# Layer 1 of a CIN tower: four full blocks through three rounded passes in place of two exact and two rounded ones

## The chip, the cores and the metric

The kernel is one program on one core of a Trainium2 chip. The metric is device time in microseconds (us), the median of the runs of a kernel. Five engines work side by side and meet only at semaphores: TensorE (PE in the rows; its weight loads are PEld), VectorE (DVE), ScalarE (ACT), GpSimd (POOL) and SyncE (SP), which issues DMAs.

## The reference

32 embedding rows of width 32 are gathered for each of 1024 samples; two layers of products of features (CIN) are formed, summed over the width, and go with 16 dense values into a small MLP.

```
e = stack([tbl_f[ids[:, f]] for f in range(32)], axis=1)      # 1024 x 32 x 32
x0 = prev = e
for W in (filter_0, filter_1):                                # 1024 x 128 and 4096 x 128
    z = einsum('bhd,bmd->bhmd', x0, prev).reshape(b, h * m, d)
    prev = relu(einsum('bpd,pn->bnd', z, W[0]))               # 128 maps
    outs.append(prev)
h = concat([sum(concat(outs, axis=1), axis=-1), dense_ctx], axis=1)
h = relu(h @ W_top1 + b_top1); h = relu(h @ W_top2 + b_top2); y = h @ W_top3
```

## The kernel before

**Groups.** The work is cut into 64 groups (`GROUPS`), each 128 samples by 4 of the 32 width positions, 512 columns (`COLS`). A group has eight steps (`STEPS`), four for each half of it (a "duo"). In every step TensorE does four fills of layer 2, of three matmuls each (`fill`, L849 to L851: low maps by high filter, high by low, high by high; a float32 value is split into a rounded part, "high", and its rest, "low", so that three rounded products stand for one exact one). Two of the fills (S) go to ScalarE, which scales them out of PSUM (L521, eight operations a step), two (V) to VectorE, which multiplies and adds them (L701, eight a step). At the end of each duo GpSimd folds the scaled tiles (L384 three times, L390), then issues two gathers of embedding rows (L370, until those are used up).

**Layer 1, one group ahead.** While group G runs, the maps of group G+1 are made. VectorE multiplies the pairs of features in two halves (`make_pairs`, L642, after steps 0 and 2); the pairs are five blocks of 128 rows, four full ones (t = 0 to 3) and a last one, half of whose rows are copies. `ROUNDED = 2` says from which full block on the rounded way is used. Blocks 0 and 1 are contracted in full float32 (`contract`, L777). For blocks 2 and 3 ScalarE rounds the pairs in two halves (`round_pairs`, L485, after step 3, each half `128 x 2 x 256`), and the last block (`take_last`, L493); VectorE subtracts the rounded pairs from the pairs (`take_rests`, L648, after step 3, 1536 columns: two full blocks and the last). TensorE then does three matmuls for each rounded block (`contract_rounded`: low filter by rounded, high filter by rounded, L790 and L791; high filter by rests, L794) and one for the last block (L772).

**Order.** Each engine's order is written out by hand: constants name the step behind which a piece stands (`FULL_AFTER` 4: the two exact blocks; `HIGH_AFTER` and `RESTS_AFTER` 5: the rounded ones; `LAST_CONTRACT_AFTER` 6; `ROUND_AFTER` and `REST_AFTER` 3). After step 6 ScalarE takes the sum (L467, relu and rounding), and VectorE makes its rest (`split_maps`, L654); TensorE's next group begins with a wait for it:

```
pe.wait_ge(maps_low_ready, G + 1)
```

**Coupling waits.** ScalarE's first scaling of a duo waits for `folded`: GpSimd's fold of the same duo one group back. VectorE's first operation of a duo waits for `fill_scaled`: ScalarE's whole first step of that duo. TensorE's V fills of a step wait for VectorE's step two back (`chain_added`). GpSimd's fold of a duo waits for VectorE's last operation on it. In step 5 VectorE also adds up the totals of the group before (`pool_total`, L672 and L676, and `pool_group`, L684).

Of the kernel before, what the change touches and what calls it, by code (L numbers as in the profile page):

```python
# [26 lines left out]
BATCH, FIELDS, WIDTH, MAPS = 1024, 32, 32, 128  # L27
DENSE, HID1, HID2 = 16, 512, 256
P = 128
BATCH_TILES = BATCH // P  # L30
TILES = 4
# [4 lines left out]
BLOCKS = 5  # L36
# [17 lines left out]

PAIRS_AFTER = [0, 2]

ROUNDED = 2
FULL_AFTER, HIGH_AFTER, RESTS_AFTER, LAST_CONTRACT_AFTER = 4, 5, 5, 6
REPEAT_AFTER = [0, 2]
LAST_COPIES, ROUND_AFTER, REST_AFTER = 3, 3, 3  # L60

# [30 lines left out]
def dlrm_tower(nc, dense, ids, tables, w_top1, b_top1, w_top2, b_top2, w_top3, filter0, filter1, out):  # L92
# [3 lines left out]
    with ExitStack() as ctx:  # L96
        def sb(name, shape, dt=fp32):
            return ctx.enter_context(nc.sbuf_tensor(name, shape, dt))
# [6 lines left out]


        identity = sb("identity", [P, P])
        filter0_sum = sb("filter0_sum", [P, BLOCKS, MAPS])
        filter1_full = sb("filter1_full", [P, FIELDS * MAPS])
        filter1_high = sb("filter1_high", [P, FIELDS * MAPS], fp32r)  # L110
        filter1_low = sb("filter1_low", [P, FIELDS * MAPS], fp32r)
# [8 lines left out]
        fields = sb("fields", [P, 2, TILES, FIELDS])  # L120
        early = sb("early", [P, FIELDS, TILES])
        early_t = sb("early_t", [P, P])

        twice = sb("twice", [P, TILES, 2 * FIELDS])

        repeated = sb("repeated", [P, 2, COLS])

        pairs = sb("pairs", [P, 2, BLOCKS, COLS])
# [2 lines left out]

        rounded = sb("rounded", [P, BLOCKS - ROUNDED, COLS], fp32r)
        rests = sb("rests", [P, BLOCKS - ROUNDED, COLS], fp32r)
        last_high, last_pairs = rounded[:, FULL - ROUNDED, :], rests[:, FULL - ROUNDED, :]
        filter0_high = sb("filter0_high", [P, FULL - ROUNDED, MAPS], fp32r)
        filter0_low = sb("filter0_low", [P, FULL - ROUNDED, MAPS], fp32r)
        last_mask = sb("last_mask", [P, 2])
# [4 lines left out]

        scaled = sb("scaled", [P, 2, 2, S_FILLS * COLS])
        total = sb("total", [P, 2, COLS])
        pooled0_wide = sb("pooled0_wide", [P, BATCH_TILES * COLS])

        pooled0 = pooled0_wide[:, :].rearrange("p (t c) -> p t c", t=BATCH_TILES)[:, :, 0:P]
# [271 lines left out]
        def _(act):  # L419
            act.wait_ge(filter1_loaded, 16)  # L420
            for n, bank in enumerate(all_banks):
# [7 lines left out]
            act.wait_ge(filter0_ready, 1)  # L429
            nc.scalar.activation(filter0_high[:, :, :], filter0_sum[:, ROUNDED:FULL, :],  # L430
                                 ACT.Copy).then_inc(filter0_rounded, 1)
# [540 lines left out]
```

## Time and profile before

| | |
|---|---|
| median of 3 runs | 1750.13 us (1750.08 to 1750.32) |
| profiled execution, its own time | 1750.55 us |
| its span, first to last instruction | 1748.8 us |
| TensorE busy | 1697.0 us, 97% |
| VectorE busy | 1554.5 us, 89% |
| GpSimd busy | 1500.4 us, 86% |
| ScalarE busy | 1363.3 us, 78% |
| granted TensorE clock | 1.000 |

Busy shares are means over the span. Of the span some 68 us come ahead of group 0's layer 2 and some 57 us from the start of the last group on; between lie 63 groups, which repeat one pattern of about 26 us. So a group's pattern is read once, and multiplied by 63. Matmuls are pipelined: the length of one record is longer than the distance from one start to the next, and the distance is what counts.

### The profile page before, as it was taken

Reading aid. Unit: us, or ns where it says so; the run is one execution under the profiler, and the core shown is the slowest. Engines: PE = TensorE matmul, PEld = TensorE weight load, DVE = VectorE, ACT = ScalarE, POOL = GpSimd, SP = SyncE. Lnnn points to the kernel's source line nnn. Section 1 sums busy time; section 2 is a strip of 40 time slices with the busy share of each in tenths; the row PEclk is TensorE's granted clock in tenths of the full one; section 3 lists DMA queues with packets and bytes.
Section 4 is the critical chain, followed back from the end, with each engine's and each line's share of the span. In section 5 each row is a group of like instructions: output and inputs, shape, how many; then the busy total and the mean of one; then the engine's idle time right before and its main releaser. Section 6 shows DMA issues by size and latency. Waiting matters only on the chain.

```text
span 1748.8 us, 35120 instructions
## 1 busy us (share of the span) xinstructions
PE 1697.0 (97%) x7037; PEld 1310.8 (75%) x7037; DVE 1554.5 (89%) x4780; ACT 1363.3 (78%) x4706; POOL 1500.4 (86%) x791
## 2 busy tenths in 40 slices
PE   0899999999999999999999999999999999999999
PEld 0577777777777777777777777777777777777774
DVE  3689999999999999999999999999999999999983
ACT  2487888887888888888788888888878878888884
POOL 7498999989989899998998999989899887777774
PEclk9999999999999999999999999999999999999999
DMA  4212212221221221221122122122122212212200
GB/s 101 86 45 79 80 52 70 80 67 55 80 81 43 79 80 45 78 80 61 61 80 73 50 81 81 44 78 80 53 69 80 70 52 78 78 42 75 78 1 1
DMA packets 87283, 115.80 MB, mean 66 GB/s; under 512 B 15752, under 2 KB 37576, under 8 KB 87257
## 3 DMA queue, kind: packets, MB, share of 16 engines
q1 hardware_dynamic: 78777, 110.80, 19.8%
q0 software_dynamic: 8192, 4.21, 1.6%
q10 hardware_dynamic: 288, 0.52, 0.1%
q14 instruction: 20, 0.16, 0.0%
q8 instruction: 6, 0.10, 0.0%
HBM read 107.22 MB, written 8.26 MB: 66 GB/s over the span
## 4 chain that ended last, share of the span: by engine, by line
PE 97%; SPq 2%; DMA 0%; DVE 0%; issue 0%; ACT 0%
PE inner L851 27%; PE inner L849 27%; PE inner L850 27%; PE maps_sum L777 6%; PE maps_sum L790 2%; PE maps_sum L794 2%; PE maps_sum L791 2%; SPq L252 1%; PE maps_sum L772 1%; PE inner L919 1%; PE inner L831 1%; PE inner L912 0%; PE inner L907 0%; PE maps_sum L761 0%; SPq L257 0%; DMA dense_in<-in_dense_ctx 0%
## 5 line engine op out<-in xcount | busy, mean ns | idle before, releaser
L521 ACT ACTIVATE scaled<-inner,fields 128x128 f32<-128x128 f32 x4096 | 1113.8, 383 | 279.8 <-PE inner L851 255.8
L384 POOL TENSOR_TENSOR scaled<-scaled 128x2048 f32<-128x2048 f32 (+2 forms) x384 | 1149.4, 2993 | 144.1 <-DVE scaled L701 121.2
L701 DVE SCALAR_TENSOR_TENSOR scaled<-inner,fields,scaled 128x128 f32<-128x128 f32 x4096 | 1129.8, 341 | 115.1 <-PE inner L851 82.4
L849 PE MATMUL inner<-filter_high,maps_low 128*128 128x512 f32 x2048 | 839.4, 410 | 1.4 <-DVE maps_low L654 1.4
L851 PE MATMUL inner<-filter_high,maps_high 128*128 128x512 f32 x2048 | 809.1, 395 | 0.0
L850 PE MATMUL inner<-filter_low,maps_high 128*128 128x512 f32 x2048 | 807.4, 394 | 0.0
L849 PEld LDWEIGHTS inner<-filter_high,maps_low 128*128 128x128 f32 x2048 | 385.8, 188 | 113.5 <-issue 24.2
L850 PEld LDWEIGHTS inner<-filter_low,maps_high 128*128 128x128 f32 x2048 | 386.4, 189 | 97.9 <-issue 15.0
L851 PEld LDWEIGHTS inner<-filter_high,maps_high 128*128 128x128 f32 x2048 | 385.3, 188 | 90.5
L370 POOL DMA_INDIRECT embedded<-in_tbl,ids_all x256 | 246.2, 962 | 70.0 <-issue 48.2
L642 DVE TENSOR_TENSOR pairs<-pairs,spread 128x1280 f32<-128x1280 f32 x126 | 186.6, 1481 | 0.2 <-issue 0.2
L777 PE MATMUL maps_sum<-pairs,filter_sum 128*128 128x512 f32 x260 | 122.1, 592 | 0.0
L648 DVE TENSOR_TENSOR rests<-pairs,rounded 128x1536 fp32r<-128x1536 f32 (+1 forms) x64 | 110.6, 1728 | 0.8 <-ACT rounded L493 0.8
L390 POOL TENSOR_TENSOR total<-scaled 128x256 f32<-128x256 f32 x128 | 94.7, 740 | 10.0
L485 ACT ACTIVATE rounded<-pairs 128x512 fp32r<-128x512 f32 x126 | 82.8, 657 | 20.3 <-DVE pairs L642 20.3
L777 PEld LDWEIGHTS maps_sum<-pairs,filter_sum 128*128 128x128 f32 x260 | 49.2, 189 | 37.4 <-issue 31.2
L476 ACT ACTIVATE spread<-repeated 128x256 f32<-128x256 f32 x126 | 55.3, 439 | 0.0
L676 DVE SCALAR_TENSOR_TENSOR spread<-total,spread 128x128 f32<-128x128 f32 x192 | 54.3, 283 | 0.1
L790 PE MATMUL maps_sum<-rounded,filter_low 128*128 128x512 f32 x126 | 49.7, 394 | 0.0
L791 PE MATMUL maps_sum<-rounded,filter_high 128*128 128x512 f32 x126 | 49.4, 392 | 0.0
L493 ACT ACTIVATE rounded<-pairs,last_mask 128x512 fp32r<-128x512 f32 x64 | 45.3, 709 | 2.8 <-DVE pairs L631 2.8
L467 ACT ACTIVATE maps_high<-maps_sum 128x512 fp32r<-128x512 f32 x64 | 38.3, 599 | 10.4 <-PE maps_sum L772 1.3
(84 smaller groups left out, 507.4 us busy)
## 6 DMA issues: line engine op xcount, KB each, us to landing
pairs<-wrapped_fields SPq DMA_DIRECT2D x313, 256.0 KB, 4.5
repeated<-wrapped_fields SPq DMA_DIRECT2D x63, 256.0 KB
wrapped_fields<-early_t SPq DMA_DIRECT2D x126, 64.0 KB
embedded<-in_tbl,ids_all POOLq DMA_INDIRECT x256
top<-in_W_top SPq DMA_DIRECT2D x2, 256.0 KB, 3.1
top<-in_W_top SPq DMA_DIRECT2D x1, 512.0 KB, 5.0
pairs<-wrapped_fields ACTq DMA_DIRECT2D x2, 256.0 KB, 4.9
ids_all<-in_ids SPq DMA_DIRECT2D x1, 112.0 KB, 2.3
```

Of the source, the lines that this page charges most:

```text
L370: pool.indirect_dma_start(embedded[:, f, bt * WIDTH:(bt + 1) * WIDTH], None, tables[f][:, :], bass.IndirectOffsetOnAxis(ap=ids_all[:, bt, ...
L384: nc.gpsimd.tensor_tensor(tiles[:, :, 0:width], tiles[:, :, 0:width], tiles[:, :, width:2 * width], ALU.add).then_inc(folded, 1)
L390: nc.gpsimd.tensor_tensor(here, tiles[:, :, 0:MAPS], tiles[:, :, MAPS:2 * MAPS], ALU.add).then_inc(folded, 1)
L521: last = nc.scalar.activation(scaled[:, duo, a, at:at + MAPS], s_banks[a][:, c * MAPS:(c + 1) * MAPS], ACT.Copy, scale=fields[:, par, j, i ...
L642: nc.vector.tensor_tensor(blocks, blocks, again, ALU.mult).then_inc(pairs_ready, 1)
L648: nc.vector.tensor_tensor(rests[:, first - ROUNDED:, :], pairs[:, par, first:, :], rounded[:, first - ROUNDED:, :].bitcast(fp32), ALU.subt ...
L701: nc.vector.scalar_tensor_tensor(out=acc, in0=v_banks[step % 2 * 2 + a][:, c * MAPS:(c + 1) * MAPS], scalar=fields[:, par, duo * 2 + a, h: ...
L777: nc.tensor.matmul(maps_sum[:, :], filter0_sum[:, t, :], pairs[:, par, t, :], start=(t == 0), stop=False).then_inc(block_contracted, 1)
L790: nc.tensor.matmul(maps_sum[:, :], filter0_low[:, at, :], rounded[:, at, :], start=(t == 0), stop=False)
L849: nc.tensor.matmul(y[:, :], low, filter1_high[:, cols], start=True, stop=False)
L850: nc.tensor.matmul(y[:, :], high, filter1_low[:, cols], start=False, stop=False)
L851: nc.tensor.matmul(y[:, :], high, filter1_high[:, cols], start=False, stop=True).then_inc(inner_ready, 1)
```

## The change

`ROUNDED` goes from 2 to 0: all four full blocks take the rounded way. `rounded` and `rests` grow to five blocks each, the high and low parts of layer 1's filter from two blocks to four. `HIGH_AFTER` goes from 5 to 4, so the eight matmuls by rounded pairs stand behind step 4. The tiles `filter0_sum` and `twice`, used only ahead of and in the first group, get no memory of their own but lie in `total`, whose first use is GpSimd's first fold. The first group's own contraction is as before. Line numbers behind the deleted and added lines are one higher after the change.

```diff
-ROUNDED = 2
-FULL_AFTER, HIGH_AFTER, RESTS_AFTER, LAST_CONTRACT_AFTER = 4, 5, 5, 6
+ROUNDED = 0
+FULL_AFTER, HIGH_AFTER, RESTS_AFTER, LAST_CONTRACT_AFTER = 4, 4, 5, 6
...
-        filter0_sum = sb("filter0_sum", [P, BLOCKS, MAPS])
...
-        twice = sb("twice", [P, TILES, 2 * FIELDS])
...
         total = sb("total", [P, 2, COLS])
+        no_total = total[:, :, :].rearrange("p a c -> p (a c)")
+        filter0_sum = no_total[:, 0:BLOCKS * MAPS].rearrange("p (t n) -> p t n", t=BLOCKS)
+        twice = no_total[:, BLOCKS * MAPS:BLOCKS * MAPS + TILES * 2 * FIELDS].rearrange("p (j f) -> p j f", j=TILES)
```

On TensorE, from the last matmul of step 4 to the first of step 6 of group 0, before (`inner0` to `inner5` are the PSUM banks of the fills; left out are the fills of step 5):

```order
L851 MATMUL inner3<-filter1_high,maps_high 128x512
L777 MATMUL maps_sum<-pairs,filter0_sum 128x512 x2
L849 MATMUL inner0<-filter1_high,maps_low 128x512
...
L790 MATMUL maps_sum<-rounded,filter0_low 128x512
L791 MATMUL maps_sum<-rounded,filter0_high 128x512
L790 MATMUL maps_sum<-rounded,filter0_low 128x512
L791 MATMUL maps_sum<-rounded,filter0_high 128x512
L794 MATMUL maps_sum<-rests,filter0_high 128x512 x2
L849 MATMUL inner0<-filter1_high,maps_low 128x512
```

and after the change:

```order
L852 MATMUL inner3<-filter1_high,maps_high 128x512
L791 MATMUL maps_sum<-rounded,filter0_low 128x512
L792 MATMUL maps_sum<-rounded,filter0_high 128x512
L791 MATMUL maps_sum<-rounded,filter0_low 128x512
L792 MATMUL maps_sum<-rounded,filter0_high 128x512
L791 MATMUL maps_sum<-rounded,filter0_low 128x512
L792 MATMUL maps_sum<-rounded,filter0_high 128x512
L791 MATMUL maps_sum<-rounded,filter0_low 128x512
L792 MATMUL maps_sum<-rounded,filter0_high 128x512
L850 MATMUL inner0<-filter1_high,maps_low 128x512
...
L795 MATMUL maps_sum<-rests,filter0_high 128x512 x4
```

The two exact matmuls behind step 4 are gone, eight rounded ones stand there, which wait for ScalarE's rounding; behind step 5 four matmuls by rests are left.

On VectorE, from the second multiplication of pairs to the first operation of step 4 of group 0, before:

```order
L642 TENSOR_TENSOR pairs<-pairs,spread 128x5x256 [waits repeated_copied]
L701 SCALAR_TENSOR_TENSOR scaled<-inner,fields,scaled 128x128 [waits chain_added,inner_ready] x2
L701 SCALAR_TENSOR_TENSOR scaled<-inner,fields,scaled 128x128 [waits chain_added] x6
L648 TENSOR_TENSOR rests<-pairs,rounded 128x1536 [waits last_high_ready,pairs_rounded]
L701 SCALAR_TENSOR_TENSOR scaled<-inner,fields,scaled 128x128 [waits inner_ready,fill_scaled]
```

and after:

```order
L643 TENSOR_TENSOR pairs<-pairs,spread 128x5x256 [waits repeated_copied]
L702 SCALAR_TENSOR_TENSOR scaled<-inner,fields,scaled 128x128 [waits chain_added,inner_ready] x2
L702 SCALAR_TENSOR_TENSOR scaled<-inner,fields,scaled 128x128 [waits chain_added] x6
L649 TENSOR_TENSOR rests<-pairs,rounded 128x2560 [waits last_high_ready,pairs_rounded]
L702 SCALAR_TENSOR_TENSOR scaled<-inner,fields,scaled 128x128 [waits inner_ready,fill_scaled]
```

Nothing moved here; the subtraction has grown from 1536 to 2560 columns. On ScalarE the two roundings grow in the same way, from `128x2x256` to `128x4x256` each.

## Rows read from the trace of the kernel before

**Rows 1.** The page: busy time by engine, and the chain that ended last.
```profile
PE 1697.0 (97%) x7037; PEld 1310.8 (75%) x7037; DVE 1554.5 (89%) x4780; ACT 1363.3 (78%) x4706; POOL 1500.4 (86%) x791
PE 97%; SPq 2%; DMA 0%; DVE 0%; issue 0%; ACT 0%
```

**Rows 2.** Timeline of PE: start us, length us, engine, line, operation.
```profile
789.78 0.40 PE L849 MATMUL inner<-filter_high,maps_low 128*128 128x512 f32 x1
...
803.62 0.40 PE L851 MATMUL inner<-filter_high,maps_high 128*128 128x512 f32 x1
...
805.80 0.39 PE L850 MATMUL inner<-filter_low,maps_high 128*128 128x512 f32 x1
...
808.12 0.40 PE L851 MATMUL inner<-filter_high,maps_high 128*128 128x512 f32 x1
...
815.57 0.39 PE L849 MATMUL inner<-filter_high,maps_low 128*128 128x512 f32 x1
```

**Rows 3.** Groups by form: count | busy us, mean ns | idle before, releaser.
```profile
L648 DVE TENSOR_TENSOR rests<-pairs,rounded 128x1536 fp32r<-128x1536 f32 x63 | 109.9, 1745 | 0.0
L485 ACT ACTIVATE rounded<-pairs 128x512 fp32r<-128x512 f32 x126 | 82.8, 657 | 20.3 <-DVE pairs L642 20.3
L648 DVE TENSOR_TENSOR rests<-pairs,rounded 128x512 fp32r<-128x512 f32 x1 | 0.7, 693 | 0.8 <-ACT rounded L493 0.8
L430 ACT ACTIVATE filter_high<-filter_sum 128x256 fp32r<-128x256 f32 x1 | 0.4, 416 | 0.3 <-DVE filter_sum L607 0.3
```

**Rows 4.** Timeline of DVE (in brackets the idle time before it).
```profile
804.15 1.74 DVE L648 TENSOR_TENSOR rests<-pairs,rounded 128x1536 fp32r<-128x1536 f32 x1
805.82 2.48 DVE L701 SCALAR_TENSOR_TENSOR scaled<-inner,fields,scaled 128x128 f32<-128x128 f32 x9
808.64 0.35 DVE L701 SCALAR_TENSOR_TENSOR scaled<-inner,fields,scaled 128x128 f32<-128x128 f32 x1 [0.34 <-PE inner L851]
...
812.12 0.35 DVE L701 SCALAR_TENSOR_TENSOR scaled<-inner,fields,scaled 128x128 f32<-128x128 f32 x1 [0.29 <-PE inner L851]
...
814.64 0.68 DVE L654 SCALAR_TENSOR_TENSOR maps_low<-maps_sum,maps_high 128x512 fp32r<-128x512 f32 x1
...
818.79 2.16 DVE L701 SCALAR_TENSOR_TENSOR scaled<-inner,fields,scaled 128x128 f32<-128x128 f32 x8 [0.44 <-ACT scaled L521]
...
827.84 2.15 DVE L701 SCALAR_TENSOR_TENSOR scaled<-inner,fields,scaled 128x128 f32<-128x128 f32 x8
829.91 1.75 DVE L648 TENSOR_TENSOR rests<-pairs,rounded 128x1536 fp32r<-128x1536 f32 x1
```

**Rows 5.** Timeline of ACT.
```profile
801.18 0.69 ACT L485 ACTIVATE rounded<-pairs 128x512 fp32r<-128x512 f32 x1
802.20 0.63 ACT L485 ACTIVATE rounded<-pairs 128x512 fp32r<-128x512 f32 x1 [0.33 <-DVE pairs L642]
802.74 0.71 ACT L493 ACTIVATE rounded<-pairs,last_mask 128x512 fp32r<-128x512 f32 x1
...
816.47 2.18 ACT L521 ACTIVATE scaled<-inner,fields 128x128 f32<-128x128 f32 x8 [0.62 <-PE inner L851]
```

**Rows 6.** Timeline of POOL around the fold behind step 3 (three L384, then L390).
```profile
804.38 9.86 POOL L384 TENSOR_TENSOR scaled<-scaled 128x2048 f32<-128x2048 f32 x3 [0.62 <-DVE scaled L701]
814.32 0.74 POOL L390 TENSOR_TENSOR total<-scaled 128x256 f32<-128x256 f32 x1
...
817.90 8.51 POOL L384 TENSOR_TENSOR scaled<-scaled 128x2048 f32<-128x2048 f32 x3 [0.48 <-DVE scaled L701]
```

**Rows 7.** Timeline of POOL and DVE where POOL ran late, behind its extra folds of pooled maps.
```profile
277.22 8.50 POOL L384 TENSOR_TENSOR scaled<-scaled 128x2048 f32<-128x2048 f32 x3
...
287.96 0.94 POOL L370 DMA_INDIRECT embedded<-in_tbl,ids_all  x1 [0.30 <-issue]
...
288.48 1.74 DVE L648 TENSOR_TENSOR rests<-pairs,rounded 128x1536 fp32r<-128x1536 f32 x1
...
288.92 9.65 POOL L384 TENSOR_TENSOR scaled<-scaled 128x2048 f32<-128x2048 f32 x3
```

## The prediction

> **What bounds the kernel now.** I read the page first [rows 1]: TensorE is busy 97% of the span, and the chain that ended last is TensorE for 97% of it. So what shortens TensorE's own work shortens the kernel, as long as no other engine takes over. That has to be read within one group, since VectorE's 89% and GpSimd's 86% leave little room.
>
> The timeline of TensorE gives the group [rows 2]. Group to group the first fill starts at 789.78 and 815.57: 25.79 us. I call a group's start on TensorE T. Inside, starts lie a constant distance apart: from 805.80 to 808.12 are ten rounded matmuls, 0.232 us each. From 803.62 to 805.80 are one rounded matmul, the two exact blocks, and one more rounded matmul: 2.18 - 0.464 = 1.716, so an exact block costs 0.858. 103 rounded matmuls (96 of layer 2, 7 of layer 1) are 23.90, and with 1.716 they make 25.61; the transpose of the early fields is the other 0.18. TensorE has no gap in a group.
>
> VectorE's timeline [rows 4] shows how near it is. It waits for TensorE in steps 5 and 6 (0.34, 0.29) and for ScalarE at the start of step 0 (0.44), 1.07 in 25.79, its other small waits aside. Its `split_maps` starts at 814.64 and TensorE's next group, which waits for it, starts its first fill at 815.57, just when the matmul before it allows [rows 2, 4]. GpSimd waits 0.62 and 0.48 in a group for VectorE [rows 6].
>
> **The change, part by part.**
>
> *TensorE.* Two exact blocks (1.716) become six rounded matmuls (6 x 0.232 = 1.392): 0.324 less a group. 25.79 - 0.32 = 25.47. Layer 1 of 63 groups is made this way (group 0's is as before): 63 x 0.324 = 20.4 us, the most the change can give.
>
> A rule would have priced this otherwise. The Trainium skill, page "FP8 and Floating Point Precision", section "TensorE Precision Notes", says that true float32 takes four passes through the array. Four passes at the rounded matmul's 0.232 would be 0.928 a block, the saving 2 x (0.928 - 0.696) = 0.464 a group, 29 us, and the time 1721 if TensorE alone set the pace. The row has 0.858 for the block, and the sum goes by the row.
>
> *VectorE.* `take_rests` goes from 1536 to 2560 columns. 1536 take 1745 ns and 512 take 693 [rows 3]: 1.027 ns a column, so 1024 more cost 1.05 us a group (were it one column per cycle with nothing saved, not more than 1.14, the whole length over its columns). I take 1.06. Against about 1.1 us of waiting, of which 0.32 goes with the shorter group, that does not fit by sums alone, so I follow the chain.
>
> Let D be VectorE's start of step 0: 818.79, 3.22 behind T of 815.57. It is set by ScalarE's whole first step, not by VectorE [rows 2, 4, 5]. The subtraction starts 829.91 - 818.79 = 11.12 behind D, with VectorE never waiting in between. Then:
> - subtraction to the first operation of step 4: 805.82 - 804.15 = 1.67, now 2.73: D + 13.85.
> - step 4: eight operations, 829.91 - 827.84 = 2.07: D + 15.92.
> - step 5: one operation 0.26, then from 808.64 to the end of the last pooling operation at 812.12 - 0.29 = 811.83, 3.19, less some 0.08 by which one operation starts ahead of the end of another: D + 19.29.
> - step 6: 2.07: D + 21.36, start of `split_maps`.
> - to TensorE's next start: 815.57 - 814.64 = 0.93: D + 22.29 = T + 25.51.
>
> Does VectorE wait for TensorE on this way? TensorE ends the second V fill of step 6 at T + 0.18 + 6 x 2.78 + 12 x 0.232 + 12 x 0.232 = T + 22.4, and its result is there some 0.2 later: D + 19.4. VectorE wants it at D + 19.55. In step 5 the margin is greater. So VectorE no longer waits there: its two waits are what the longer subtraction uses up. VectorE's way round gives 25.51, if 0.93 is really needed; the first fill was not held back before, so it may be some 0.08 less, 25.43.
>
> *ScalarE.* The two roundings grow from 512 to 1024 columns: 657 against 416 ns for 256 more [rows 3], so about 0.45 more each. The first starts at 801.18 and would end at 802.3, where the second starts anyway, which had waited 0.33 for the pairs [rows 5]; the second ends at 803.3 and the last block's at 803.95. TensorE wants the rounded pairs behind step 4, one distance after 803.62 [rows 2]: 803.85, a margin of 0.5. VectorE wants them and the last block at 804.15: a margin of 0.2 less a semaphore's tenth. ScalarE's step 4 then starts near 804.0; its first fill is done at 805.2, and TensorE writes that bank again at 803.85 + 8 x 0.232 = 805.7; its second at 806.3, wanted at 806.4. So ScalarE's additional 0.9 us is hidden, narrowly. If it were not, each of these waits would add its lateness to TensorE's group.
>
> *GpSimd.* Its fold behind step 3 starts 0.23 after the subtraction (804.38 to 804.15). The three L384 take 9.86 there and 8.51 behind step 7, 1.35 more, and the subtraction still runs 1.51 after the fold's start [rows 4, 6]. Where GpSimd was late, starting at 288.92, 0.44 behind the subtraction, the fold took 9.65 [rows 7]: 0.21 later, 0.21 shorter. So the fold stands still until the subtraction ends, and its end hangs on that end: the longer subtraction puts it 1.06 later. The Trainium skill, page "SBUF — State Buffer", section "Who interferes with whom", gives the reason: a VectorE instruction with two SBUF inputs and a GpSimd instruction that reads SBUF contend for a shared port, and the second to issue is blocked fully until the first ends. By that rule, the trace agrees.
>
> Who is late next? ScalarE's step 0 of the next group waits for this fold. The fold ends at 814.32 + 0.74 = 815.06, 10.91 behind the subtraction's start, now 11.97. ScalarE can start some 0.1 later and ends its step so that VectorE's D comes 818.79 - 816.47 = 2.32 behind; 11.12 later is the next subtraction. That way round is 11.97 + 0.1 + 2.32 + 11.12 = 25.51.
>
> So three ways round lie within a tenth of each other: 25.47 (TensorE), 25.43 to 25.51 (VectorE), 25.51 (subtraction, fold, ScalarE). I take the longest, 25.51: 0.28 a group, 63 x 0.28 = 17.6 us.
>
> *The rest.* ScalarE's and VectorE's preparation of two more filter blocks costs some 0.2 us each ahead of TensorE's first work and is hidden by the wait for the dense input. The buffers laid in `total` are last read before GpSimd's first fold and cost nothing. Their price if that cover is gone is under 0.5 us once.
>
> **The sum.** 1750.55 - 17.6 = 1732.9 for the profiled execution; the median of the runs before is 0.4 lower than that execution, so 1732.5.
>
> **The rivals.**
> - *A narrow cover fails* (rounding or banks on ScalarE, or `maps_low` at the group's start, where TensorE would stand still). Margins of 0.1 to 0.2 us speak for it, the rows' steadiness against it. A wait of 0.1 to 0.25 a group on a ring that has no slack gives 25.6 to 25.75: 1738 to 1747.
> - *VectorE sets the pace and nothing is won.* If the longer subtraction cost 1.14 and operations that had waited were slower without the wait, 0.03 each over the 24 of steps 4 to 6, the way round is 25.51 + 0.08 + 0.7 = 26.3, slower; with a third of that it is 25.8, no change: 1750. The operations of steps 1 and 2 already run unwaited at the same 2.07, which speaks against it.
> - *GpSimd becomes the bound; slower than before.* Its own work is 817.90 - 0.48 - 804.38 = 13.04 for the fold behind step 3 with its gathers, and 288.92 - 277.22 = 11.70 for the other [rows 6, 7]: 24.74, with 1.06 more 25.80. The extra folds of pooled maps (about 1.25 every eighth group) make it 25.96. With gathers in 52 groups that is 52 x 0.16 = 8 us slower, less 11 x 0.28 = 3 in the groups without: 1755. It decides if the additional 1.06 stays when GpSimd is late. But rows 7 show a late fold losing less, one for one, so GpSimd falls some 0.3 behind and no further; and there a gather ran across the subtraction's start at its usual 0.94. GpSimd's lateness then never reaches ScalarE. The other order, in which a fold still runs when the subtraction comes and holds VectorE up, needs the fold behind step 7, which ends at 817.90 + 8.51 + 0.08 + 0.74 = 827.2 [rows 6], to end 2.7 later, at 829.9; GpSimd's lateness of some 0.8 by then doesn't reach that far.
>
> **How the numbers follow.** Forecast (25.46 to 25.6: 1729 to 1738): 0.66. First rival 0.17, second 0.06, third 0.08, something cheaper than read, as the four passes, 0.03. By the bound a measurement can tell here, 0.2% or 3.5 us, faster means under 1746.6: 0.66 + 0.03 + 0.16 of the first rival, 0.85. Same is the rest of that rival and most of the second, 0.05; slower is what is left of the second and the third, 0.10. Range: the lower end is TensorE's bound, 1729.7, less a little for its reading: 1728.5. The upper end takes in most of the first rival: 1745. What is left out is about 0.15.
>
> **What would show it.** In the profile after: eight matmuls in a row behind step 4 at 0.232, no exact ones from group 1 on; a group of 25.5; the subtraction at 2.80 us; VectorE no longer waiting in step 6; the fold behind step 3 at 10.6 to 10.9; GpSimd without a wait ahead of its fold behind step 7; perhaps a few hundredths of waiting of TensorE for `maps_low`, or of ScalarE for the fold. The prediction is wrong if TensorE stands still for tenths of a microsecond at a group's start or behind step 4, or if the fold behind step 3 costs GpSimd the full 1.06 also when late.

## The result: 9 us slower, and the profile after

| | before | after |
|---|---|---|
| median | 1750.13 us (1749.38 to 1750.36) | 1759.12 us (1758.6 to 1760.0) |
| ratio, 95% interval | | 1.0052 [1.0038, 1.0067] |
| span of the profiled execution | 1748.8 us | 1757.2 us |

The forecast was 1732.5. The direction was wrong, and the time lies outside the range.

The page after, in answer to [rows 1], and groups by line that answer to [rows 3]:

```profile
PE 1697.5 (97%) x7163; PEld 1328.2 (76%) x7163; DVE 1599.4 (91%) x4780; ACT 1408.1 (80%) x4706; POOL 1563.7 (89%) x791
PE 60%; POOL 31%; issue 3%; DVE 2%; SPq 2%; ACT 1%; DMA 0%; DVEq 0%; ACTq 0%; POOLq 0%
L371 POOL DMA_INDIRECT embedded<-in_tbl,ids_all x256 | 259.1, 1012 | 69.3 <-issue 42.9
L486 ACT ACTIVATE rounded<-pairs 128x1024 fp32r<-128x1024 f32 x126 | 136.6, 1086 | 8.5 <-DVE pairs L643 5.0
```

TensorE's busy share still reads 97%, and that tells nothing: a record is longer than the distance to the next, so a short stop between records hardly shows. The chain tells it. It was TensorE for 97% of the end; now GpSimd has 31% of it.

Subtractions on VectorE are a good clock of the groups: one stands in each, always at the same place. From the first to the last of them are 62 groups. They took (1680.42 - 82.50) / 62 = 25.77 us each before. After, it is (1689.15 - 81.80) / 62 = 25.92. That mean hides two kinds of group: 54 of 25.74 (they alternate between about 25.71 and 25.78), and 8 that are longer by 11.7 us in sum. The two kinds have different causes.

**An ordinary group.** Timeline of TensorE behind step 4, and of VectorE, GpSimd and ScalarE in the same group, in answer to [rows 2, 4 to 6]. Columns: start us, length us, engine, line, operation, in brackets the idle time before it.

```profile
809.58 0.39 PE L852 MATMUL inner<-filter_high,maps_high 128*128 128x512 f32 x1
809.81 0.40 PE L791 MATMUL maps_sum<-rounded,filter_low 128*128 128x512 f32 x1
...
811.41 0.40 PE L792 MATMUL maps_sum<-rounded,filter_high 128*128 128x512 f32 x1
811.64 0.39 PE L850 MATMUL inner<-filter_high,maps_low 128*128 128x512 f32 x1
...
820.96 0.40 PE L852 MATMUL inner<-filter_high,maps_high 128*128 128x512 f32 x1
821.43 0.49 PE L850 MATMUL inner<-filter_high,maps_low 128*128 128x512 f32 x1
```
```profile
810.38 2.82 DVE L649 TENSOR_TENSOR rests<-pairs,rounded 128x2560 fp32r<-128x2560 f32 x1
813.11 2.68 DVE L702 SCALAR_TENSOR_TENSOR scaled<-inner,fields,scaled 128x128 f32<-128x128 f32 x10
...
824.99 2.16 DVE L702 SCALAR_TENSOR_TENSOR scaled<-inner,fields,scaled 128x128 f32<-128x128 f32 x8 [1.01 <-ACT scaled L522]
...
836.11 2.82 DVE L649 TENSOR_TENSOR rests<-pairs,rounded 128x2560 fp32r<-128x2560 f32 x1
```
```profile
810.66 10.90 POOL L385 TENSOR_TENSOR scaled<-scaled 128x2048 f32<-128x2048 f32 x3
821.63 0.74 POOL L391 TENSOR_TENSOR total<-scaled 128x256 f32<-128x256 f32 x1
```
```profile
822.67 2.17 ACT L522 ACTIVATE scaled<-inner,fields 128x128 f32<-128x128 f32 x8 [1.20 <-PE inner L852]
```

The eight rounded matmuls stand 0.232 apart and nothing waits ahead of or behind them: TensorE's saving is there, and ScalarE's rounding is hidden. The ring subtraction, fold, ScalarE, VectorE closes as the prediction drew it, but in one place it is longer. The fold ends at 822.37 and ScalarE starts at 822.67: 0.30, not 0.1. So the ring is 11.99 + 0.30 + 2.32 + 11.12 = 25.73. The profile puts ScalarE's wait down to TensorE, but the fold was the later of the two: before, ScalarE started 0.90 behind the group's first fill (815.57 to 816.47 in [rows 2, 5]), here 1.24 (821.43 to 822.67). The long group below, where the wait is put down to GpSimd, has the same 0.30. The group lasts as long as its ring: 836.11 - 810.38 = 25.73.

TensorE pays for it at the group's start. Its first fill comes 0.47 behind the matmul before it (820.96 to 821.43) in place of 0.23: it stands still until VectorE, which the ring holds back, has made `maps_low`. That is one of the signs by which the prediction said it would be wrong.

**A long group.** The same engines 20 groups earlier, behind the extra folds of pooled maps (L398, L401):

```profile
276.18 0.75 POOL L398 TENSOR_TENSOR pooled_wide<-pooled_wide 128x256 f32<-128x256 f32 x1
277.01 0.46 POOL L401 TENSOR_TENSOR pooled_wide<-pooled_wide 128x128 f32<-128x128 f32 x1
277.43 8.50 POOL L385 TENSOR_TENSOR scaled<-scaled 128x2048 f32<-128x2048 f32 x3
286.00 0.74 POOL L391 TENSOR_TENSOR total<-scaled 128x256 f32<-128x256 f32 x1
286.89 0.96 POOL L371 DMA_INDIRECT embedded<-in_tbl,ids_all  x1
288.16 3.08 POOL L371 DMA_INDIRECT embedded<-in_tbl,ids_all  x1 [0.30 <-issue]
291.25 8.49 POOL L385 TENSOR_TENSOR scaled<-scaled 128x2048 f32<-128x2048 f32 x3
299.82 0.74 POOL L391 TENSOR_TENSOR total<-scaled 128x256 f32<-128x256 f32 x1
```
```profile
287.60 2.82 DVE L649 TENSOR_TENSOR rests<-pairs,rounded 128x2560 fp32r<-128x2560 f32 x1
```
```profile
300.86 2.17 ACT L522 ACTIVATE scaled<-inner,fields 128x128 f32<-128x128 f32 x8 [2.16 <-POOL total L391]
```

The second gather starts 0.56 after the subtraction and takes 3.08 in place of 0.94: it stands until the subtraction ends, 290.42, and needs some 0.8 more. The fold, wanted at about 287.9, starts at 291.25, runs its undisturbed 8.49 and ends 12.96 behind the subtraction, not 11.99 (300.56; ScalarE starts at 300.86). ScalarE waits for it, and with it the ring: this group takes 26.69. Seven such groups (26.65 to 26.78) cost 6.7 us; six of them stand behind extra folds of pooled maps, and one, from 1250 us, behind a wait of 1.38 ahead of a gather at 1249.30.

**The longest group**, once in the run, 30.75 us:

```profile
507.64 0.96 POOL L371 DMA_INDIRECT embedded<-in_tbl,ids_all  x1 [0.15 <-issue]
511.75 0.95 POOL L371 DMA_INDIRECT embedded<-in_tbl,ids_all  x1 [3.14 <-DVE scaled L702]
512.72 8.50 POOL L385 TENSOR_TENSOR scaled<-scaled 128x2048 f32<-128x2048 f32 x3
521.30 3.31 POOL L391 TENSOR_TENSOR total<-scaled 128x256 f32<-128x256 f32 x1
```
```profile
524.88 2.17 ACT L522 ACTIVATE scaled<-inner,fields 128x128 f32<-128x128 f32 x8 [3.94 <-POOL total L391]
```
```profile
526.07 0.50 PE L850 MATMUL inner<-filter_high,maps_low 128*128 128x512 f32 x1 [3.34 <-ACT scaled L522]
...
529.13 0.63 PE L852 MATMUL inner<-filter_high,maps_high 128*128 128x512 f32 x1
529.56 0.63 PE L850 MATMUL inner<-filter_high,maps_low 128*128 128x512 f32 x1
```

In the kernel before, the same gather, the end of the fold behind it, and ScalarE's step 4:

```profile
509.86 0.95 POOL L370 DMA_INDIRECT embedded<-in_tbl,ids_all  x1 [3.09 <-DVE scaled L701]
...
519.40 0.74 POOL L390 TENSOR_TENSOR total<-scaled 128x256 f32<-128x256 f32 x1
```
```profile
520.40 2.18 ACT L521 ACTIVATE scaled<-inner,fields 128x128 f32<-128x128 f32 x8 [0.60 <-PE inner L851]
```

The 114th gather (number 113 from 0) waits 3.14. The row puts it down to an operation of VectorE for which the program has no gather wait, so the real cause isn't named. It is no work of this change: before, the same gather waits 3.09. There the fold behind step 7 ended at 520.14, 0.37 ahead of the subtraction at 520.51, and the lateness was swallowed. Here the last operation of that fold starts 0.09 after the subtraction (521.21) and stands behind it, 3.31 in place of 0.74, and ScalarE waits 3.94.

The rest is TensorE's clock. TensorE stood still for 3.34 waiting for ScalarE to empty a bank. A microsecond after it went on, its granted clock fell to the lower of its two levels, 1.2 in place of 2.4 GHz. Busy time of the engines from 527.20 to 530.80, with the granted clock, the DMA share and GB/s at the end:

```profile
527.20:530.80 3.60, 3.60 (x9) 2.85 (x10) 2.48 (x9) 2.33 (x9) 3.60 (x1) 0.53 0.04 5
```

There nine matmuls stand some 0.42 apart in place of 0.232 (529.13 to 529.56 is 0.43): from 527.10 to 530.84 they take 3.74 in place of 2.09, 1.65 more. So of the 5.0 us of this group some 3.3 are the wait and 1.7 the clock.

The sum from the first subtraction to the last: with all groups at the ordinary length, 62 x (25.737 - 25.773) = -2.2; the long groups +11.7; together +9.5, measured 1607.35 - 1597.92 = +9.4. What comes ahead and behind is 1.0 shorter: +8.4 in the span.

### The profile page after: what moved, and what is told of

Read it like the earlier page. It is cut to its first block, busy times and chain, and to the rows that moved or that the text cites. A ratio compares the mean times of both kernels' runs of the same rounds, so it can differ in the third digit from the quotient of the medians.

```text
span 1757.2 us, 35312 instructions
## 1 busy us (share of the span) xinstructions
PE 1697.5 (97%) x7163; PEld 1328.2 (76%) x7163; DVE 1599.4 (91%) x4780; ACT 1408.1 (80%) x4706; POOL 1563.7 (89%) x791
## 4 chain that ended last, share of the span: by engine, by line
PE 60%; POOL 31%; issue 3%; DVE 2%; SPq 2%; ACT 1%; DMA 0%; DVEq 0%; ACTq 0%; POOLq 0%
POOL scaled L385 24%; PE inner L850 17%; PE inner L852 17%; PE inner L851 17%; POOL embedded L371 5%; PE maps_sum L795 2%; POOL total L391 2%; PE maps_sum L792 2%; PE maps_sum L791 2%; DVE scaled L702 2%; SPq L253 1%; PE inner L920 1%; PE inner L832 1%; PE maps_sum L773 1%; ACT scaled L522 1%
## 5 line engine op out<-in xcount | busy, mean ns | idle before, releaser
L385 POOL TENSOR_TENSOR scaled<-scaled 128x2048 f32<-128x2048 f32 (+2 forms) x384 | 1197.4, 3118 | 89.9 <-DVE scaled L702 66.8
L850 PE MATMUL inner<-filter_high,maps_low 128*128 128x512 f32 x2048 | 822.2, 401 | 10.4 <-ACT scaled L522 5.8
L649 DVE TENSOR_TENSOR rests<-pairs,rounded 128x2560 fp32r<-128x2560 f32 (+1 forms) x64 | 178.3, 2786 | 0.8 <-ACT rounded L494 0.8
L486 ACT ACTIVATE rounded<-pairs 128x1024 fp32r<-128x1024 f32 x126 | 136.6, 1086 | 8.5 <-DVE pairs L643 5.0
L792 PE MATMUL maps_sum<-rounded,filter_high 128*128 128x512 f32 x252 | 99.1, 393 | 0.0
L791 PE MATMUL maps_sum<-rounded,filter_low 128*128 128x512 f32 x252 | 99.1, 393 | 0.0
L795 PE MATMUL maps_sum<-rests,filter_high 128*128 128x512 f32 x252 | 68.9, 395 | 0.0
L795 PEld LDWEIGHTS maps_sum<-rests,filter_high 128*128 128x128 f32 x252 | 47.5, 188 | 11.3
L791 PEld LDWEIGHTS maps_sum<-rounded,filter_low 128*128 128x128 f32 x252 | 47.3, 188 | 11.3
L792 PEld LDWEIGHTS maps_sum<-rounded,filter_high 128*128 128x128 f32 x252 | 47.3, 188 | 10.7
```

The costliest lines, as they stand in the source:

```text
L385: nc.gpsimd.tensor_tensor(tiles[:, :, 0:width], tiles[:, :, 0:width], tiles[:, :, width:2 * width], ALU.add).then_inc(folded, 1)
L649: nc.vector.tensor_tensor(rests[:, first - ROUNDED:, :], pairs[:, par, first:, :], rounded[:, first - ROUNDED:, :].bitcast(fp32), ALU.subt ...
L791: nc.tensor.matmul(maps_sum[:, :], filter0_low[:, at, :], rounded[:, at, :], start=(t == 0), stop=False)
L792: nc.tensor.matmul(maps_sum[:, :], filter0_high[:, at, :], rounded[:, at, :], start=False, stop=False)
L795: nc.tensor.matmul(maps_sum[:, :], filter0_high[:, at, :], rests[:, at, :], start=False, stop=False).then_inc(block_contracted, 1)
L850: nc.tensor.matmul(y[:, :], low, filter1_high[:, cols], start=True, stop=False)
```

## Experiments

The theory from the trace (G): a group is held by the ring through the fold, 25.74; and when GpSimd is late enough for a gather to start inside the subtraction, that gather takes 2.1 us more. Rivals: VectorE's own way round is longer than 25.51 (V); the rounded matmuls or ScalarE's wider rounding stop TensorE somewhere (T).

### Is it the length of the subtraction?

The changed kernel with the subtraction cut back to 1536 columns. First form:

```diff
-                        take_rests(G + 1, 1 - par, ROUNDED)
+                        take_rests(G + 1, 1 - par, 2)
...
+            nc.vector.memset(rests[:, 0:2, :].bitcast(fp32), 0.0)
```

> The changed kernel with VectorE's subtraction cut back to its old 1536 columns (blocks 2, 3 and the last); the rests of blocks 0 and 1 are left out of the result (zeros stand in their place), TensorE's twelve rounded matmuls and ScalarE's wider rounding stay. Theory G (the longer subtraction holds GpSimd's folds and gathers up, and through them ScalarE and VectorE): TensorE's group of 25.45 becomes visible, 1730 us. Rival V (VectorE's own longer work sets the pace): the same 1730. Rival T (the eight rounded matmuls behind step 4 wait for ScalarE's rounding, or banks come free late): stays near 1759.

Measured: 1812.61 (ratio 1.0355 [1.0338, 1.0372]). It answered another question. Every second group took about 28.5 and the others 25.3; the page's row of the instruction queue and VectorE's timeline show where:

```profile
q14 instruction: 165, 1.35, 0.3%
822.34 2.16 DVE L702 SCALAR_TENSOR_TENSOR scaled<-inner,fields,scaled 128x128 f32<-128x128 f32 x8 [3.78 <-PE inner L853]
```

165 packets of instructions in place of 20, and VectorE stands 3.78 at one place of the loop while nothing that it needs is late. It looks as if the loop's own instructions arrived late, moved by the one that was added ahead of it; that was not tested further. The second form adds none. The rests of blocks 0 and 1 are left out of the result in both forms; in the second TensorE reads those of block 2 in their place, in the same number of matmuls:

```diff
-                        nc.tensor.matmul(maps_sum[:, :], filter0_high[:, at, :], rests[:, at, :], start=False,
+                        nc.tensor.matmul(maps_sum[:, :], filter0_high[:, at, :], rests[:, max(at, 2), :], start=False,
```

> The changed kernel with VectorE's subtraction cut back to 1536 columns, and not one instruction added or removed: for blocks 0 and 1 TensorE multiplies the rests of block 2 in place of their own, so the result leaves their rests out. In the first try of this an additional fill of zeros on VectorE had shifted its program, and a wait of 3.3 us stood in every second group. Theory G (the additional 1024 columns of the subtraction are what costs): 1729 to 1731, groups of 25.45 on TensorE, no long groups. Theory T (ScalarE's rounding is late for the eight matmuls behind step 4): 1759.

Measured: 1729.85 (ratio 0.9884 [0.9867, 0.99]), as expected. TensorE's 20.4 us are real (20.3 measured), ScalarE's wider rounding costs nothing that can be measured here, and T falls: the whole loss hangs on the subtraction's 1024 columns. It doesn't yet tell G from V.

### Ring through the fold, or VectorE's way round?

The folds made upside down: what ScalarE writes first is folded first, and ScalarE waits for a third of the fold at a time. The same work in the same order on every engine; only the point at which ScalarE may start moves.

```diff
-                    nc.gpsimd.tensor_tensor(tiles[:, :, 0:width], tiles[:, :, 0:width], tiles[:, :, width:2 * width],
+                    nc.gpsimd.tensor_tensor(tiles[:, :, mid:mid + width], tiles[:, :, mid:mid + width],
+                                            tiles[:, :, low:mid], ALU.add).then_inc(folded, 1)
...
-                    if i == 0 and positive(G * DUOS + (duo - 1)):
+                    if i in (0, 2, 3) and positive(G * DUOS + (duo - 1)):
-                        act.wait_ge(folded, (G * DUOS + (duo - 1)) * FOLDS)
+                        act.wait_ge(folded, (G * DUOS + (duo - 2)) * FOLDS + {0: 1, 2: 2, 3: 4}[i])
```

> The changed kernel with GpSimd's folds turned upside down (the sums go into the upper half of the scaled tile in place of the lower), so that ScalarE's first step of a duo needs only the first of the four fold operations of the duo before last, its third two of them and its fourth all. Same work on every engine. Theory G: the ring from the subtraction over the fold and ScalarE's first step to the next subtraction (25.73) is cut, and a late GpSimd holds nobody up: the group falls to VectorE's own way round, 25.5, or TensorE's 25.45, and the long groups vanish: 1731 to 1736. Rival V: if VectorE's own work were the bound at 25.74, about 1750 (the jumps gone alone). Rival T: 1759.

Measured: 1752.16 (ratio 1.0015 [1.0005, 1.0024]). The time missed, and the groups split the question. The groups from 158 to 490 us take 25.50 and the last nine 25.48, close to the 25.51 of the predicted way round, so V falls and the ring is confirmed. From 542 us, behind the odd wait of the 114th gather, to the end of the gathers (1453 us) they take 25.85, and 27.06 behind the extra folds:

```profile
613.06 10.97 POOL L386 TENSOR_TENSOR scaled<-scaled 128x2048 f32<-128x2048 f32 x3
624.12 0.74 POOL L393 TENSOR_TENSOR total<-scaled 128x256 f32<-128x256 f32 x1
...
627.23 8.49 POOL L386 TENSOR_TENSOR scaled<-scaled 128x2048 f32<-128x2048 f32 x3
```
```profile
619.81 3.07 DVE L651 TENSOR_TENSOR rests<-pairs,rounded 128x2560 fp32r<-128x2560 f32 x1
```

The fold behind step 3 now starts 7.4 behind the subtraction. The fold behind step 7, not the one behind step 3, still runs when the subtraction comes: it takes 10.97 in place of 8.5, and the subtraction itself 3.07 in place of 2.82, as it has to wait for the operation that runs. With the cover gone, GpSimd's own work is the bound: between 613.06 and 638.91, where the next such fold starts, 25.85, GpSimd waits for nobody. A control, the kernel before with the same edit and no other:

> A control: the kernel before with the folds made upside down and nothing else. TensorE bounds the group there and the ring through the fold has slack, so every theory expects no change: 1748 to 1751. If it came out under 1746, the ring through the fold would have bounded the kernel before too, and the base for all sums would be wrong.

Measured: 1749.63 (ratio 0.9996 [0.9987, 1.0006]): no change, as expected. Before, the ring had slack.

### The extra folds of pooled maps

Seven of the eight moved behind the last gathers:

```diff
-                if left == 1:
+                if left == 1 and bt == BATCH_TILES - 1:
...
+                if n >= 104 and n % 2 == 0 and (n - 104) // 2 < BATCH_TILES - 1:
+                    fold_pooled((n - 104) // 2)
```

> The changed kernel with GpSimd's seven extra folds of pooled maps moved from every eighth group to behind its last gathers, where GpSimd has time to spare; all else is as it was. Theory G: six groups of 26.7 us become ordinary ones of 25.74 (6 x 0.95 = 5.7), and the one of 30.75, where an odd 3.1 us wait of a gather met a GpSimd already late, falls to 26.7 at most: 1749 to 1754. Rivals V and T: GpSimd's extra folds have no part in it, 1759.

Measured: 1754.05 (ratio 1.0022 [1.0012, 1.0031]), at the upper end of what was expected. The six groups of 26.7 behind pooled folds are gone, those are now 25.70 to 25.72; left is the one behind the wait ahead of the gather (1244.24 here), 26.77. The longest group missed its expectation: it should have fallen to 26.7 at most and took 31.45. GpSimd was not late ahead of it (the gather at 492.02 starts 0.69 ahead of the subtraction), so the odd wait alone is enough. TensorE stood still for 3.36 there, and its clock was at 0.50 from 524 to 528 us. Where the gather of 288.16 took 3.08, it now starts ahead of the subtraction:

```profile
286.06 0.94 POOL L371 DMA_INDIRECT embedded<-in_tbl,ids_all  x1 [0.30 <-issue]
286.76 2.82 DVE L651 TENSOR_TENSOR rests<-pairs,rounded 128x2560 fp32r<-128x2560 f32 x1
287.02 10.90 POOL L385 TENSOR_TENSOR scaled<-scaled 128x2048 f32<-128x2048 f32 x3
```

### The wide work without the gain

The wide rounding and the subtraction of 2560 columns stay, TensorE makes blocks 0 and 1 exactly again; the four rounded matmuls of blocks 2 and 3 stay behind step 4:

```diff
-                    if high:
+                    if t < 2 and high:
+                        contract(G, par, t)
+                    elif t < 2:
+                        pass
+                    elif high:
```

> The cost side of the change alone: ScalarE's roundings and VectorE's subtraction at their new width, but TensorE contracts blocks 0 and 1 exactly, behind step 4, as before, and blocks 2 and 3 rounded (their six matmuls where the change has twelve); the result is as before. Theory G: TensorE's 25.79 is the base, GpSimd falls behind at the extra folds and six groups take 26.7 and one 31: 1750 + 6 x 0.9 + 5 = 1760 to 1762, so that TensorE's saving was worth only 2 us in the change. If the costs were additive to TensorE's saving (20.4 us), it would be 1779.

Measured: 1763.87 (ratio 1.0077 [1.006, 1.0094]), 2 above the expected range and far from the 1779 of plain addition: 1759 + 20 would be the sum if TensorE's saving were being collected in the changed kernel. It isn't; only 5 of the 20 are. Its ordinary groups take 25.84, not the 25.79 that the expectation started from. Its longest takes 28.95, 3.1 more than those: TensorE stood still for 2.61, and its clock did not fall.

### A smaller step

The kernel before with `ROUNDED = 1`: three blocks rounded, one exact, subtraction of 2048 columns, and `twice` laid in `total` for room. First with the rounded matmuls left behind step 5, then behind step 4:

```diff
-ROUNDED = 2
+ROUNDED = 1
```
```diff
-FULL_AFTER, HIGH_AFTER, RESTS_AFTER, LAST_CONTRACT_AFTER = 4, 5, 5, 6
+FULL_AFTER, HIGH_AFTER, RESTS_AFTER, LAST_CONTRACT_AFTER = 4, 4, 5, 6
```

> The kernel before with ROUNDED = 1: one exact block behind step 4, three rounded ones behind step 5, a subtraction of 2048 columns (0.53 us longer, half of the change's 1.06). Theory G: TensorE saves 0.162 a group, 10 us; GpSimd's own work is 24.74 + 0.53 + 0.16 for the pooled folds = 25.43 and stays below TensorE's 25.61; the ring over the fold is 25.2; but where a pooled fold makes a gather start inside the subtraction, it is held for up to 2.2 us, which may cost a few tenths six times: 1740 to 1743. Rival V: VectorE's work of half the change still fits: also 1740. A kernel in which rounding itself costs TensorE time would not gain.

> ROUNDED = 1 with the matmuls by rounded pairs behind step 4 as in the change (HIGH_AFTER 4), so that 2.25 us of layer 1 stand between TensorE's steps 4 and 5, as against 0.86 in the run before and 1.72 in the kernel before. If the 26.07 us groups of ROUNDED = 1 came from S banks that ScalarE had not read yet in step 5, they fall to TensorE's 25.62: 1739 to 1742. If they came from the subtraction of 2048 columns or from GpSimd: still 1769.

The first: 1769.24 (ratio 1.011 [1.0093, 1.0127]), a miss. Groups of 26.07, and in the waits between 300 and 1300 us a row that no other kernel has at this size (total us, times, longest):

```profile
PEld inner L849 <- ACT scaled L521: 46.8, 77, 1.6
```

With one exact block alone behind step 4, TensorE comes to step 5's first bank 0.86 us after step 4 and ScalarE has not read it. The second: 1746.52 (ratio 0.9981 [0.9971, 0.999]), 4.5 above the expected range. Its ordinary groups take the expected 25.61, so it was the banks that had held the first; six groups behind pooled folds take 26.15 to 26.18, and one takes 29.78, behind the 114th gather, with TensorE's clock at 0.50 from 523 to 525 us.

### Versions that are meant to win

The changed kernel with both edits from above (folds upside down, pooled folds late), and the same with GpSimd given time to catch up: 12 gathers issued ahead of the groups. In `best_try` every eighth duo issues one gather in place of two, in `best2` every sixteenth issues none:

```diff
-            for n, (bt, f) in enumerate(rows[:FIELDS + AHEAD]):
+            for n, (bt, f) in enumerate(rows[:FIELDS + AHEAD + 12]):
...
+                count = 0 if n % 16 == 3 and n < 96 else GATHERS
```

> The changed kernel with the folds made upside down and seven extra folds of pooled maps moved behind the last gathers; the gathers stay as they are. Theory G: groups of 25.50 until gather 113's odd wait of some 3 us (near 500 us); from there GpSimd is late with nothing to catch up by, so groups of 25.85 until the gathers end, 37 groups x 0.35 = 13 above the 1733 of an undisturbed ring: 1742 to 1748. Rival (the jumps come from the extra folds alone): 1733 to 1738.

> The changed kernel with three edits on GpSimd: the folds upside down (ScalarE's waits earlier), the extra folds of pooled maps behind the last gathers, and twelve of the loop's gathers issued ahead of the loop, where GpSimd stands idle for 16 us (every eighth duo then issues one in place of two). Theory G: groups of 25.5 us (VectorE's way round), no mode in which a gather waits for the subtraction until the odd wait of 3.1 us at gather 113, and after it GpSimd's own pace of about 25.6 at most: 1733 to 1740. Rival V (the longer subtraction on VectorE costs more than its way round shows): 1750 or above.

> The changed kernel with three edits: the folds made upside down, so that ScalarE waits for one third of the fold at a time; seven of the eight extra folds of pooled maps moved behind the last gathers; and twelve gathers issued ahead of the groups, one pair less in each of six groups, so that the gathers of a new batch tile stay the first of their pair. Theory G (the ring through GpSimd's fold holds a group at 25.74; what makes it slower than before is GpSimd being late, so that a gather starts inside the subtraction and stands until its end): groups of 25.50 nearly everywhere, and a spare 2 us every few groups takes up the odd wait of gather 113: 1734 to 1740. Rival (GpSimd's own work, 25.8 in a group with gathers and a held gather, is the bound whatever the order): groups of 25.85 in the groups with gathers, 1742 to 1752.

Measured: `upfold_late` 1744.82 (ratio 0.9971 [0.996, 0.9983]); `best_try` 1741.52 (0.9952 [0.9935, 0.9968]), a little above its range; `best2` 1733.3 (0.9906 [0.989, 0.9923]). In `upfold_late` groups take 25.50 until the odd wait and 25.85 from 541 to 1446 us: as expected. In `best_try` the first gather of a new batch tile had become the second of its pair, and waited 1.7 to 3.8 us; with pairs kept whole that is gone. In `best2` TensorE has 97% of the chain again, and groups take 25.50; after the odd wait four groups (25.7 to 25.9) are enough to get out. One thing there bears on the theory: from 567 to 720 us gathers are held as in the changed kernel, and the groups are still 25.50. GpSimd and ScalarE there, with a subtraction that starts at 592.58:

```profile
593.16 3.04 POOL L371 DMA_INDIRECT embedded<-in_tbl,ids_all  x1 [0.30 <-issue]
596.22 8.51 POOL L386 TENSOR_TENSOR scaled<-scaled 128x2048 f32<-128x2048 f32 x3
604.81 0.74 POOL L393 TENSOR_TENSOR total<-scaled 128x256 f32<-128x256 f32 x1
```
```profile
604.62 2.18 ACT L528 ACTIVATE scaled<-inner,fields 128x128 f32<-128x128 f32 x8 [0.68 <-PE inner L858]
```

The gather takes 3.04, and ScalarE starts its step 0 before the fold has ended. So a held gather costs the group nothing as long as ScalarE need not wait for the whole fold and GpSimd's own work fits. `upfold` shows the same from 286 to 490 us: gathers of 2.81 to 3.37 in groups of 25.50. And the kernel before with `ROUNDED = 1`, rounded matmuls behind step 4, and both edits:

> The kernel before with ROUNDED = 1 (three blocks rounded, subtraction of 2048 columns), the rounded matmuls behind step 4, the folds upside down and seven extra pooled folds moved behind the gathers. Theory G: TensorE's work bounds the group, 25.79 - 0.16 = 25.61 (63 x 0.16 = 10 us under the kernel before), and the jumps that cost the same kernel 6 us without the two edits are gone: 1738 to 1742. Rival (the jumps stay, as they come from the longer subtraction alone): 1745 to 1748.

Measured: 1739.07 (ratio 0.9938 [0.9921, 0.9954]), as expected: TensorE 97% of the chain, no group above 25.75.

## Why the prediction was wrong, point by point

- **TensorE's saving, 0.324 a group:** right. `short_rests_b` collects all of it, 1729.85. The four passes of the Trainium skill's page "FP8 and Floating Point Precision" would have made it 1721; the row's 0.858 was the better price.
- **The subtraction, +1.06:** right: 2.82 long, 2.73 to the next operation.
- **VectorE's way round, 25.51:** right as far as can be told. From D to `split_maps` it takes 21.37 (799.24 to 820.61), 21.36 predicted; its waits for TensorE in steps 5 and 6 are used up as said; and 25.50 is what `upfold` and `best2` come down to. TensorE's own 25.46 in `short_rests_b` is only 0.04 below that.
- **ScalarE's cover, narrow:** right. It held; the first rival, which had it fail, was wrong for this change (a wait of its kind came in `rounded1`). That the ordinary group of 25.74 lies in this rival's 25.6 to 25.75 is luck: TensorE does stand still at the group's start, but the additional 0.2 comes from the step from GpSimd to ScalarE, which the rival doesn't have.
- **The ring through the fold, 25.51:** right in its parts but for one term, the step from the fold's end to ScalarE's start: 0.1 taken, 0.30 measured. The ring was drawn, and it was the longest of the three, 0.22 longer than read. Of that, 0.20 is this one term. Over 62 groups the 0.22 are 14 of the 26.6 us by which the forecast missed; with the base, one group's 25.79 where the mean is 25.77, they turn 17.6 us of gain into 2.2. [rows 6] have the fold's end and [rows 5] ScalarE's start in the kernel before, but with slack between them, so they bounded nothing, and no row was given for the tenth. One place of the trace of before shows the step: behind the odd wait, where ScalarE's step 4 starts 0.60 late, the fold ends at 519.40 + 0.74 = 520.14 and ScalarE starts at 520.40, 0.26 later. Before, that ring was 10.91 + 0.30 + 2.32 + 11.12 = 24.65, with 1.1 of slack; the longer subtraction took it all.
- **"GpSimd falls some 0.3 behind and no further ... a gather ran across the subtraction's start at its usual 0.94":** this is the step that failed and made the kernel slower; the term above, the fold's end to ScalarE, is the other that was wrong. GpSimd's lateness did reach ScalarE. It cost 11.7 us in eight groups, 6.7 of them in seven groups with a held gather. In ordinary groups GpSimd is indeed 0.28 to 0.35 behind. But [rows 7] show a gather that started *ahead* of the subtraction (287.96 against 288.48). One that starts *after* it is held. The trace of before had both cases, and I had read only the harmless one (the second of these starts 0.04 ahead, at the edge):

```profile
520.51 1.75 DVE L648 TENSOR_TENSOR rests<-pairs,rounded 128x1536 fp32r<-128x1536 f32 x1
521.56 1.52 POOL L370 DMA_INDIRECT embedded<-in_tbl,ids_all  x1 [0.30 <-issue]
...
1242.32 1.75 DVE L648 TENSOR_TENSOR rests<-pairs,rounded 128x1536 fp32r<-128x1536 f32 x1
1242.28 2.61 POOL L370 DMA_INDIRECT embedded<-in_tbl,ids_all  x1 [0.31 <-issue]
```

- **"GpSimd's lateness of some 0.8 by then doesn't reach that far"**, to the end of the fold behind step 7: wrong in one group. Behind the odd wait it reached 0.09 past the subtraction's start, the fold's last operation was held for 3.31, and the group took 5.0 more. The 3.09 of the same gather stood in the trace of before.
- **The third rival, GpSimd, slower, 1755, chance 0.08:** nearest to what came, by the point from which it was said to decide (the additional 1.06 stays when GpSimd is late). It was not a steady 0.16 in each of 52 groups, though, but jumps in eight. It deserved far more than 0.08: GpSimd's sum of 25.80 stood above the forecast's group.

The time by the corrected steps: 25.74 for the group, seven late groups at 0.95 and one at 5.0, gives 1759. All three terms are read from the trace after; that they are separate causes is what the experiments show: `late_pooled` takes away the six behind pooled folds, `upfold` the ring (25.50 until the odd wait), and `best2` the whole loss. The split of the longest group's 5.0 into wait and clock is read from its rows; `wide_exact`, where the clock did not fall, agrees with 3.1 for the wait.

What stays open: why the 114th gather (number 113 from 0) waits 3.1 to 3.4 us. It does so in all 14 kernels, the one before included, and in `best2`, where that gather comes 57 us earlier, it does so at 454.66: it goes with the gather, not with the time. The other odd wait, 1.36 to 1.38 in most kernels, stands ahead of number 226, twice 113, so it looks like something that comes round every 113 gathers. No run takes it away.

## What to carry to other kernels

A ring that closes through a third engine's semaphore has to be priced with that pair's own delay. Where the ring has slack, its usual groups don't show it: look for the rare group in which the one engine did wait for the other, or keep it as an unknown, here of 0.1 to 0.3 each round, times 63. If an engine's own work comes within a per cent of the group, look up its late groups one by one (rare extra work, one odd wait), with every instruction and from both sides of the instruction that it collides with: on which side it starts decides. And a change that moves the bound can be worth its price once the next ring is cut: the same passes that lost 9 us gain 17 with the folds turned over and GpSimd's work spread (turned over alone, in the kernel before, the folds gave nothing; the other two edits were not run there).

## What was new of the hardware

- **A gather against a two-input subtraction.** Of gathers issued near a subtraction of 2.8 us, those that started 0.35 ahead or more took 0.94 to 0.97; 0.55 to 0.6 behind its start 3.02 to 3.09; 0.86 behind 2.79 (the changed kernel and `best2`). In `r1_best`, whose subtraction is 2.28 long, one at +0.00 took 3.12, at +0.27 2.84, at +1.17 1.92. Each held gather ends 0.81 to 0.85 after the subtraction. Between -0.1 and 0 either happens: in `r1_best` two at -0.07 took 0.94 and 3.17. The Trainium skill, page "SBUF — State Buffer", section "Who interferes with whom", has it that whoever issues first keeps the port that VectorE and GpSimd share for its whole instruction, and that a VectorE instruction with two SBUF inputs contends with what reads SBUF on GpSimd. By that rule, the trace agrees, with the gather as the reader: its row names `ids_all`, the indices, as an input. The same section infers that such a subtraction leaves descriptor generation alone; for this gather the runs show otherwise, 3.08 against 0.94, and whether it is the reading of the indices or another part of its work that is held is open.
- **The other order.** A subtraction that comes while GpSimd's fold behind step 7 runs takes 3.07 (`upfold`) in place of 2.82, in the groups of the extra folds up to 4.33.
- **From GpSimd's last write to ScalarE's start** lie 0.30 us (822.37 to 822.67; 300.56 to 300.86), 0.26 in the one place of before.
- **TensorE's clock after a stop.** Behind a stop of 3.34 us (the changed kernel), 3.36 (`late_pooled`) and 2.50 (`rounded1_high4`) the granted clock fell to about 0.5 for some microseconds; behind one of 2.61 (`wide_exact`) it did not. So these stops don't tell by their length alone whether it falls.
- **One more VectorE instruction** ahead of the loop went with 1812.61 in a kernel whose other form took 1729.85. The row that differs is that of the instruction queue (165 packets against 20); the wait itself is put down to TensorE. The cause was not tested.
